# Storing normalised rows as they come, with their two weights in a transfer of their own, and reordering the set-up of the first turn

## The edit

The rows' 256 floats are stored group by group as they are normalised, and the two weights of all rows in one transfer later. The copy of x into the output goes behind the stores, half of it ahead of the weights' transfer and half behind it. The weights are computed before the prefix's scan; the selection is kept in the order (tile, expert), and the matmul reads it by expert. The split of the first xT, the first q and k and their bias go behind the order; the first root goes ahead of the first gathered rows on ScalarE and VectorE, and its table is loaded earlier.

```diff
             for g in range(4, NG):
                 load_group(g)
-            for k in range(INIT):
+            def begin_out(k):
                 sp.dma_start(out_flat[k], x_flat[k]).then_inc(s["out_begun"], 16)
...
+            def store_rows(g):
+                sp.wait_ge(s["xn_low"], g + 1)
+                sp.wait_ge(s["xn_high"], g + 1)
+                tiles = slice(g * G4, (g + 1) * G4)
+                sp.dma_start(xn_t[:, tiles, 0:D], xn_all[:, tiles, 0:D]).then_inc(s["xn_written"], 16)
+
+            for g in range(NG - 2):
+                store_rows(g)
             sp.wait_ge(s["attn_split"], 2)
             load_piece(0, 0)
             load_piece(0, 1)
-            sp.wait_ge(s["xn_high"], NG)
+            for g in range(NG - 2, NG):
+                store_rows(g)
+            for k in range(INIT // 2):
+                begin_out(k)
             sp.wait_ge(s["weighted"], 1)
-            for g in range(NG):
-                sp.dma_start(xn_t[:, g * G4:(g + 1) * G4, :], xn_all[:, g * G4:(g + 1) * G4, :]).then_inc(s["xn_written"], 16)
+            sp.dma_start(xn_t[:, :, D:ROW], xn_all[:, :, D:ROW]).then_inc(s["factors_written"], 16)
+            for k in range(INIT // 2, INIT):
+                begin_out(k)
...
             wait("order_ready", 1)
             wait("xn_written", 16 * NG)
+            wait("factors_written", 16)
...
             weights_hi(0, 1)
+            nc.scalar.preload_act_table_set("natural_log_exp_and_others")
             act.wait_ge(s["gap_ready"], 1)
...
+            root_start(0)
             rows_hi(0)
-            nc.scalar.preload_act_table_set("natural_log_exp_and_others")
-            root_start(0)
...
             def two_best():
+                dve.wait_ge(s["routed"], NG - 1)
+                step(V.memset(arr(0), 1.0))
...
-                V.tensor_tensor(sel.rearrange("p (e n) -> p n e", e=NE)[:, n, :], top[:, 0, n, :], top[:, 1, n, :],
+                V.tensor_tensor(sel.rearrange("p (n e) -> p n e", e=NE)[:, n, :], top[:, 0, n, :], top[:, 1, n, :],
                                 ALU.add).then_inc(s["sel_ready"], 1)
...
             two_best()
+            row_weights()
...
-            step(V.memset(arr(4), 1.0), base)
-
             dve.wait_ge(s["prefix_ps"], 1)
-            step(V.tensor_tensor_scan(incl[:, 1:513], arr(4), S[:, 1, :], 0.0, ALU.mult, ALU.add), base)
+            step(V.tensor_tensor_scan(incl[:, 1:513], arr(0), S[:, 1, :], 0.0, ALU.mult, ALU.add), base)
...
-                if b == 0:
-                    hi_lo_x(0)
-                    row_weights(base)
-                if b == 5:
-                    bias_qk(0)
...
             V.tensor_scalar(tok_of[:, :], place_of, 1, None, ALU.logical_shift_right).then_inc(s["order_ready"], 1)
+            hi_lo_x(0)
...
             V.tensor_reduce(z_row[:, 1:2], high_tok[:, 0:P - US], AX.X, ALU.max).then_inc(s["z_made"], 1)
+            bias_qk(0)
...
+            square_sums(0)
+            half_squares(0)
             values(0)
-            square_sums(0)
+            refine_root(0)
             rows_lo(0)
-            half_squares(0)
-            refine_root(0)
...
             pe.wait_ge(s["sel_ready"], 1)
-            MM(S[:, 0, :], upper[:, :], sel, start=True, stop=True)
-            MM(S[:, 1, :], onesb[:, :], sel, start=True, stop=True).then_inc(s["prefix_ps"], 1)
+            by_expert = sel.rearrange("p (n e) -> p e n", e=NE)
+            MM(S[:, 0, :], upper[:, :], by_expert, start=True, stop=True)
+            MM(S[:, 1, :], onesb[:, :], by_expert, start=True, stop=True).then_inc(s["prefix_ps"], 1)
...
-                if b == 1:
-                    project_qk(0)
...
+            project_qk(0)
             pe.wait_ge(s["qk_biased"], 1)
             project_v(0)
```

More of the change, by code:

```diff
@@ L208, in attention_and_experts @@
             sel_ready prefix_ps ends_ready ends_ps ends_built ends_mm perm_built perm_scaled perm_mm order_ready xn_written
-            gap_ready gap_exp weighted masks_made z_made z_ps z_diagonal z_spread target_made xs_ready xT_ps xT_ready qk_ps qk_biased sq_ready ss_ready log_ready half_ready root_begun rms_ready qw_ready
+            gap_ready gap_exp weighted factors_written masks_made z_made z_ps z_diagonal z_spread target_made xs_ready xT_ps xT_ready qk_ps qk_biased sq_ready ss_ready log_ready half_ready root_begun rms_ready qw_ready
             qkn_ready v_ps halo_moved xTh_ready v_ready qkT_ps khalo_ready q_kept k_kept s_ps merged max_ready
@@ L709, in two_best, with row_weights @@
                 V.tensor_tensor(m1[:, n], m1[:, n], m0[:, n], ALU.subtract).then_inc(s["gap_ready"], 1)
-            def row_weights(base):
+            def row_weights():
                 dve.wait_ge(s["gap_exp"], 1)
                 n = slice(0, NT)
[L714 to L718, removed]
+                step(V.tensor_scalar(w1[:, n], gap_e[:, n], 1.0, None, ALU.add))
+                step(V.reciprocal(w0[:, n], w1[:, n]))
+                step(V.tensor_tensor(w1[:, n], w0[:, n], gap_e[:, n], ALU.mult))
+                step(V.tensor_tensor(m0[:, n], w0[:, n], w1[:, n], ALU.subtract))
+                step(V.tensor_tensor(swap[:, n], swap[:, n], m0[:, n], ALU.mult))
                 V.tensor_tensor(xn_all[:, n, D], w1[:, n], swap[:, n], ALU.add)
```

## What the kernel has to compute

```python
xn = _layernorm(x)                                  # 8192 x 256
topk_vals, topk_idx = jax.lax.top_k(xn @ Wr.T, 2)   # 8 experts
w_flat = softmax(topk_vals).reshape(-1)
sort_idx = jnp.argsort(topk_idx.reshape(-1))
rev = sort_idx // 2
chunks = xn[rev].reshape(8, 2048, 256)              # equal chunks, one for each expert
h = gelu(einsum('ecd,edf->ecf', chunks, W1))
eo = einsum('ecf,efd->ecd', h, W2).reshape(-1, 256)
out = zeros.at[rev].add(eo * w_flat[sort_idx][:, None])
```

## The kernel as it stood

| | |
|---|---|
| median of 3 runs | 1426.64 us (1425.39 to 1430.2) |
| the profiled execution's own time | 1425.1 us |
| its span | 1423.4 us |
| PE busy | 1320.7 us (93%) |
| DVE, ACT, POOL busy | 1116.5, 1061.4, 854.2 us |
| mean granted TensorE clock | 0.969 of full speed |

### One profiled run, no edit

How to read it: one execution, slowest core, us unless ns; L and a number is a source line. 1 busy time by engine, 2 the same in 40 slices (tenths; PEclk the granted TensorE clock), 3 DMA queues, 4 the chain that set the end, 5 groups by cost and what they waited for, 6 DMA issues and landing times.

```text
span 1423.4 us, 43162 instructions
## 1 busy us (share of the span) xinstructions
PE 1320.7 (93%) x15410; PEld 1232.8 (87%) x15411; DVE 1116.5 (78%) x2172; ACT 1061.4 (75%) x3381; POOL 854.2 (60%) x998
## 2 busy tenths in 40 slices
PE   6746999999999999999999999999999999999994
PEld 6735999998999899988999899998999899998993
DVE  7696877878779777877779777877779777877783
ACT  4644777877778687877778687877778687877782
POOL 6302666666666666666666666666666666666663
PEclk9967999999999999999999999999999999999997
DMA  9653322353225422352225422352224422342224
GB/s 335 213 175 109 72 40 37 68 101 44 40 37 108 61 41 40 64 99 41 41 38 106 63 39 39 66 100 41 41 37 103 67 37 38 67 71 40 42 39 52
DMA packets 81180, 102.86 MB, mean 72 GB/s; under 512 B 7800, under 2 KB 74880, under 8 KB 81024
## 3 DMA queue, kind: packets, MB, share of 16 engines
q0 software_dynamic: 51344, 58.88, 28.8%
q1 hardware_dynamic: 29808, 43.61, 9.4%
HBM read 52.06 MB, written 58.79 MB: 78 GB/s over the span
## 4 chain that ended last, share of the span: by engine, by line
PE 52%; DMA 11%; issue 9%; ACT 9%; DVE 5%; POOL 5%; POOLq 1%; DVEq 0%; ACTq 0%
PE hidden_ps L1128 17%; PE ffn_ps L1185 11%; PE attn_ps L1028 8%; ACT scratch L590 6%; DMA out_dram<-xn_all 6%; PE scores_ps L1170 4%; PE scores_ps L1213 4%; POOL out_dram L417 3%; DMA out_dram<-side,places_first 2%; DMA out_dram<-side,places_second 2%; PE scores_ps L1028 2%; PE scores_ps L1192 2%; DVE nmax L913 2%; PE scores_ps L1200 1%; PE scores_ps L1120 1%
## 5 line engine op out<-in xcount | busy, mean ns | idle before, releaser
L590 ACT ACTIVATE scratch<-scores_ps,nmax 128x64 f32<-128x64 f32 x1024 | 304.7, 328 | 46.9 <-DVE nmax L913 46.9
L1128 PE MATMUL hidden_ps<-gTh,w1h 128*128 128x256 f32 x1024 | 307.7, 301 | 5.9 <-ACT hh L557 3.3
L1128 PE MATMUL hidden_ps<-gTl,w1h 128*128 128x256 f32 x1024 | 291.8, 285 | 0.0
L1185 PE MATMUL ffn_ps<-w2h,hh 128*128 128x256 f32 x1024 | 291.0, 284 | 0.8 <-DVE w2l L800 0.5
L1128 PE MATMUL hidden_ps<-gTh,w1l 128*128 128x256 f32 x1024 | 291.2, 284 | 0.0
L1185 PE MATMUL ffn_ps<-w2l,hh 128*128 128x256 f32 x1024 | 285.2, 278 | 0.0
L1185 PE MATMUL ffn_ps<-w2h,hl 128*128 128x256 f32 x1024 | 284.7, 278 | 0.0
L417 POOL DMA_INDIRECT out_dram<-side,places_second x128 | 225.8, 1764 | 35.8 <-issue 32.8
L417 POOL DMA_INDIRECT out_dram<-side,places_first x128 | 203.7, 1592 | 61.4 <-issue 52.9
L590 ACT ACTIVATION_READ_ACCUMULATOR scratch<-scores_ps,nmax 128x1 f32 x1024 | 226.1, 221 | 0.0
L1128 PEld LDWEIGHTS hidden_ps<-gTh,w1h 128*128 128x128 f32 x1024 | 198.7, 194 | 13.1 <-ACT hh L557 9.3
(11 more groups left out here) (223 smaller groups left out, 3094.0 us busy)
## 6 DMA issues: line engine op xcount, KB each, us to landing
raw<-in_L_ffn_W_dram SPq DMA_DIRECT2D x32, 512.0 KB, 4.2
normed_rows<-xn_all SPq DMA_DIRECT2D x16, 516.0 KB, 8.8
xn_all<-in_L_attn_x_dram SPq DMA_DIRECT2D x16, 512.0 KB, 8.6
out_dram<-xn_all POOLq DMA_DIRECT2D x7, 1024.0 KB, 9.8
xg<-normed_rows,toks POOLq DMA_INDIRECT x128
out_dram<-side,places_first POOLq DMA_INDIRECT x128
out_dram<-side,places_second POOLq DMA_INDIRECT x128, 3.9
out_dram<-xn_all POOLq DMA_DIRECT2D x1, 896.0 KB, 9.0
```

Of the source, the lines that this page charges most:

```text
L590: ex = nc.scalar.activation(e_sb[:, jj * DC + ag % DC, ag // DC, :], S[:, jj, ag * P:ag * P + WIN], ACT.Exp, bias=nmax[:, u:u + 1], accum_ ...
L1128: return MM(HB[:, q % 2, (f % 2) * UNIT:(f % 2 + 1) * UNIT], (w1h, w1l, w1h)[k][:, c, f * P:(f + 1) * P], (gTh, gTh, gTl)[k][:, c, :], sta ...
L1185: last = MM(FM[:, n * D:(n + 1) * D], h[:, c, rows], w[:, c, :], start=(n == 0 and c == 0 and k == 0), stop=(n == US - 1 and c == FCH - 1 ...
```

## A guess before measuring

The prediction took a chain, not a busy engine, to bound the kernel where the change acts; 6.7 + 2.7 + 1.3 - 3, less about 1, gave some 7 us, hence 1420 us, range 1413 to 1429.

## On the chip

New time over old: 0.9962, so close to no change.

The kernel after took 1422.21 us (median of 7 runs, 1419.2 to 1423.48) against 1426.87 us of the kernel before beside it; the ratio is 0.9962, 95% interval 0.9949 to 0.9976. A second comparison of the same two kernels gave 1422.34 against 1426.51 us, ratio 0.9974 (0.9959 to 0.9988). The change makes the kernel some 4 to 5 us faster.

A forecast was written before the change was run, and what follows sets the result against it.

The forecast's parts named there:

- The wait of 6.7 us taken out: Between the order and GpSimd's first indices: the rows' stores drain behind the router stage, removing a wait of about 6.7 us.
- A shorter way to the order, by 2.7 us: In the permutation: xT's split and the row weights leave its first batches, 2.7 us; plain selection write about repays weights' move.
- Three us given back by q, k, their squares and the root: Behind the order, ahead of ScalarE's copy of the gathered rows: first q, k, squares and root cost 3 us.
- The table load of 1.28 us off the path: At ScalarE's work around the gathered rows: the table load leaves the path, a gain of 1.28 us, summed as 1.3.
- One us for transfers that the first gather meets: At the first gather of rows: other transfers meet it and take back about 1 us of the gain.
- The rival: 8192 pieces of 8 bytes that take twice as long as the whole rows and end at 1441 us: Weights' transfer, from about 76 to 80 us, lands near 137; kernel ends about 1441 us; any slower end had chance 0.14.

## Review

### Why the forecast held, and where it missed

The time was forecast at 1420 us, some 7 us faster, in a range of 1413 to 1429; measured were 1422.2 against 1426.9 us, ratio 0.9962 (0.9949 to 0.9976), and 0.9974 (0.9959 to 0.9988) in a second comparison. The way and the main wait were right. The sizes were not right term by term. The part of the kernel that the forecast added up gained 6.4 us, and that this lies so near its sum of 6.7 is in part luck: an order that came 0.7 us earlier than forecast, and 1 us for transfers that the gather did not meet, made up for a table load whose removal gave nothing. Of the 6.4 us the whole kernel shows 4.7 and 4.2.

**The main cause.** Before, GpSimd waited 6.7 us (110.2 to 116.9 us) for the last of sixteen stores of the normalised rows, with the order of the rows already made; after, it takes the first indices 0.36 us behind the order. From the end of the router stage to the first w2 product, called the stretch here, this makes most of a gain of 6.4 us (74.8 to 68.4 us, and 75.0 to 68.4 in a second pair of traces). It was shown by taking each half of the change alone. With only the transfers changed, the wait fell from 6.7 to 0.36 us, the stretch to 70.4 us, and the kernel took 0.9968 of before (0.9955 to 0.9981). With only the order of work changed, the whole rows are stored as before but from 74.9 us instead of 86.1, are drained some 2 us ahead of the order, and the wait is 0.26 us, the stretch 68.9 us and the time 0.9961 of before (0.9946 to 0.9976). The two halves remove the same wait, so their gains of 4.4 and 5.9 us don't add up; put on top of the new order of work, the early stores bring some 0.4 us.

**The wait of 6.7 us taken out.** Forecast in full; measured 6.71 us before and 0.36 after. Right.

**A shorter way to the order, by 2.7 us.** Measured 3.4: counted from the first maximum of the router's logits, the order is ready after 43.3 us instead of 46.7. The plain write of the selection takes 0.69 instead of 2.44 us, which pays for the weights put ahead of the scan, as forecast: the scan starts 11.2 us behind the first maximum, against 11.8.

**Three us given back by q, k, their squares and the root.** The size was right, and so was q and k's part in it; the place was not. It was put on ScalarE's copy of the gathered rows, which would stand behind the root. But ScalarE did the root (118.37 to 118.95 us) while TensorE still transposed those rows, and its copy waited only 0.43 us. What came later were the transposes themselves: 8.4 us behind the indices instead of 5.6. The gathered rows had landed by about 115.4 us, when GpSimd's product with their weights began, but TensorE stood behind q, k and v and then behind a small product, which waited for VectorE, and VectorE was splitting w1 until 117.3. With q and k put back into the permutation the order came 0.5 us later, the transposes waited for the gather alone and came 1.0 us sooner behind the indices, and the stretch was 66.65 us, 1.8 shorter than after. So moving q and k behind the order cost 0.5 us net up to the transposes, by one trace against two; the kernel's times, 0.9955 of before against 0.9962 and 0.9974, don't tell the two apart.

**The table load of 1.28 us off the path.** Off ScalarE's chain behind the gather, as forecast, but nothing of it is seen in the end: from the transposes to the first w2 product it took 15.9 and 16.3 us in two traces of before, and 16.3 in both of after. The step left out what comes to bind next. The chain that ended last, after (start us, us, what):

```profile
119.34 1.87 issue
121.22 5.28 PE hidden_ps L1137 x24
126.53 0.46 ACT hf L568
```

Before, this chain ran over ScalarE: its copy of the rows, the table load, the root, the split of w2. After, it runs over TensorE's first 24 products with w1. They ran at a granted clock of 0.50 of full speed (1.2 GHz) nearly to their end and took 5.1 us from 121.2, against 4.2 in the first trace of before (125.0 to 129.2), where the clock rose to 1.00 at about 128; and they start 3.0 instead of 2.6 us behind the transposes. With q and k put back, where the clock rose as early behind the transposes as in that trace of before, the same way took 15.0 us. That the table load is the 0.9 us between 15.9 and 15.0 was not isolated.

**One us for transfers that the first gather meets.** Not in the kernel after, where the pieces of w2 are issued at 116.2 us, when the gathered rows are there. It may be real where they come earlier: in the two kernels that issue them 3.3 us behind the indices (the one with the transfers alone, and the one with q and k put back), it took 7.5 us from the indices to the transposes and not 5.6, with transfers of 250 to 380 GB/s across the gather's end. No run moved these pieces alone.

**The rival: 8192 pieces of 8 bytes that take twice as long as the whole rows and end at 1441 us.** It did not come. The transfer of the weights was issued at 77.5 us and landed after 14.2, at about 91.7, 18 us ahead of the order, while the 8192 whole rows had taken about 30 us (86.1 to 116). By the Trainium skill, "DMA: Bandwidth & Descriptors", Specifications, pieces under 512 B cost a read-modify-write. If they did here, the 14.2 us hold it, and it was off the path. The 1441 us do not come out of this rival's own terms: weights that land near 137 us hold the first indices some 20 us longer than the 116.9 of before, which makes some 1445 to 1447.

**What the forecast had no term for.** The turns behind the set-up took longer in the traces of the kernel after. From the maximum of the first turn's scores to that of the last it was 1254.5 and 1254.3 us in two traces of before, 1256.5 in both of after, 1256.2 to 1258.5 in the three kernels between. The difference lies in the seven turns behind a change of expert: they sum to 164.2 and 164.3 us before, 166.7 and 166.0 after. The first of them, before and after (maximum of the scores in this turn and in the next):

```profile
313.98 1.22 DVE L913 TENSOR_REDUCE nmax<-scores_ps 128x16 f32<-128x1024 f32 x1
...
336.02 1.21 DVE L913 TENSOR_REDUCE nmax<-scores_ps 128x16 f32<-128x1024 f32 x1
```

```profile
310.21 1.21 DVE L923 TENSOR_REDUCE nmax<-scores_ps 128x16 f32<-128x1024 f32 x1
...
334.39 1.22 DVE L923 TENSOR_REDUCE nmax<-scores_ps 128x16 f32<-128x1024 f32 x1
```

This turn took 22.0 us before and 24.2 after, but 23.3 and 23.1 in second traces; single ones scatter from 21.9 to 24.4 us in the traces of before and after, and to 25.3 in the others. In these turns GpSimd lets its adds into the output wait for the attention rows of the last expert, some 10 to 12 us from the issue of these rows to the first add. These seven waits sum to 77.5 and 77.2 us before, and to 78.7 to 79.3 in the five other traces, which is more than half of the difference. With 6.4 us gained ahead of the turns and some 2 lost in them, 4.4 remain, which fits the medians (4.7 and 4.2). Two traces of before are few beside such a scatter. Why these turns are slower in the traces with the change, or with a part of it, stays open: nothing in them was changed, and no run isolated it.

### What to carry to other kernels

When a transfer ends last, look for what lets it start late: here 8 bytes of weights held back 1 KB of row each, and computing the weights 11 us earlier removed the wait as fully as splitting the transfer did. Two remedies for one wait do not add up, so price the second on top of the first. When one engine's work leaves a path, look for the next that binds: here, with a table load taken off ScalarE's way, TensorE's products at 1.2 GHz ended last, and the stretch behind the gather got no shorter. And work moved off a path onto the stretch behind it has to be followed on every engine there: it was TensorE's and VectorE's order of work, not the chain that was looked at, that held the gathered rows.

### What the runs showed of the hardware

- 8192 pieces of 8 bytes, written to DRAM in one transfer, landed 14.2 us after their issue, about half the time of 8192 rows of 1032 bytes in sixteen transfers (some 30 us, 86.1 to 116).
- Reading the selection by expert, in steps of eight bf16 numbers, made the prefix's matmul slower: 1.08 us against 0.63 for the same 128 x 512, both at a granted clock of 0.50. VectorE's write of it in steps of 64 numbers had cost 2.44 us, the plain one 0.69.
- The split of w1 on VectorE took 3.16 us after and 2.36 before. After, GpSimd had begun to square q and k just before it (114.05 us), and GpSimd's copy of the next indices took 1.18 us, not 0.18, and ended at 117.35, when the split had ended at 117.30. The Trainium skill, "SBUF — State Buffer", section "SBUF: two separate sides", describes the ports that VectorE and GpSimd share as a lock, held for a whole instruction; these lines agree with it.
- The pace of TensorE's products in the router stage nearly doubled (16 of them in 1.9 us instead of 3.5) about 5 us earlier or later in different traces of one and the same kernel, and the end of that stage moved with it by 2.9 us (63.5 to 66.4). The granted clock in the records of two such traces of the kernel before was 1.00 on both sides of this change.
